# A two-layer feature-crossing network in nine tiles: layer 1 regrouped into 4 features by 32 hidden rows, the loads and their order changed

## The chip, the cores and the metric

The kernel runs on the 8 cores of one Trainium2 chip. Each core takes 256 of the 2048 samples and needs nothing from the others. The metric is the device time in microseconds of the slowest core.

## The reference

39 embedding rows of 16 numbers per sample are gathered, crossed in two layers, summed over the 16 numbers and put through a small tower:

```python
e = jnp.stack([tbl_0[ids[:, 0]], ..., tbl_38[ids[:, 38]]], axis=1)      # (2048, 39, 16)
def _cin_layer(h, h0, W, b):
    z = jnp.einsum('bhd,bmd->bhmd', h, h0)
    z = z.reshape(z.shape[0], -1, z.shape[-1])
    y = jnp.einsum('oc,bcd->bod', W, z) + b[None, :, None]
    return jax.nn.relu(y)
y0 = _cin_layer(h0, h0, W0, b0)                      # 128 rows of 39*39 products
next_hidden, direct0 = (y0[:, :64, :], y0[:, 64:, :])
direct1 = _cin_layer(next_hidden, h0, W1, b1)        # 128 rows of 64*39 products
result = jnp.sum(jnp.concatenate([direct0, direct1], axis=1), axis=-1)
h = jnp.concatenate([result, dense_ctx], axis=1)
h = jnp.maximum(h @ W_top1 + b_top1, 0.0)            # 208 -> 512
h = jnp.maximum(h @ W_top2 + b_top2, 0.0)            # 512 -> 256
y = h @ W_top3                                       # 256 -> 1
```

## The kernel before

**Tiles and slots.** A core's 256 samples are cut into nine tiles of 16, seven times 32, and 16 samples (L20); 32 samples by 16 numbers are the 512 columns of a full tile. Work runs in nine slots (t = 0 to 8). In slot t the kernel does layer 1 of tile t ("p" jobs), layer 0 of tile t+1 ("q" jobs) and prepares the features of tile t+2 (the "x" job). The order of a slot is written out in ORDER (L55): q0 q1 p0 p1 q2 p2 q3 p3 p4 x p5 to p9, fourteen jobs and the x job. A job is two chunks of 128 rows by 512 columns, q3 a single one with a short rest.

**Layer 0.** TensorE adds pairs of features with a 0/1 matrix (`broadcast`, L652), ScalarE squares the sums (`squares`, L469), and TensorE weighs the squares (`weigh`, L664) into `y0p`. ScalarE evicts `y0p` three times (`layer0_out`, L480): hidden rows into both halves of `y2`, a PSUM tensor, and the direct rows into `r0`.

**Layer 1.** Chunk by chunk the product of two features with 64 hidden rows each is formed on VectorE (`product`, L563): `xb`, feature rows spread over 64 partitions, times `y2`. TensorE weighs it into `y1p`, ScalarE evicts that into `r1` (`layer1_out`), VectorE sums over the 16 numbers (`sum_direct1`, L580).

**Whole and split.** A job is weighed "whole", as float32, or "split": ScalarE copies the high part rounded into `zh` (L540), VectorE or GpSimd subtracts it from `z` into `zl` (`split_low`, L329), and TensorE multiplies high by high weights, high by low weights and low by high weights. Which jobs are whole and which of the subtractions GpSimd does is fixed by lists for slots 0 to 2, 3 to 5, 6 to 7 and 8 (L69 to L77). VectorE does a subtraction two jobs after the product, TensorE weighs five jobs after it (LAG). There are seven buffers of `z`, `zh` and `zl`.

**Features.** GpSimd gathers a tile's rows from the table three slots ahead, ten gathers per full tile, one behind each product (L437 to L440). SP stores them to the DRAM tensor `feature_rows` (`store`), fetches them back by feature into `xf` (`fetch`), and spreads them over partitions into `xb` (`load`, L379: two loads per p job, each behind the product that last read the place). On SP's queue tile u's twenty loads come first, with the store of tile u+2 behind the eighth pair, and the fetch of tile u+2 behind the last. The x job: ScalarE rounds `xf` into `xt` (`x_high`), VectorE (tiles up to 5) or GpSimd (from tile 6) forms the low part (`x_low`, L339) in front of product p8.

**Around it.** Weights of layer 0 are prepared in the first 25 us, with eight warm-up matmuls (L738) behind; the tower's first 240 columns are done inside slot 8, the last 16 at the end.

Of the kernel before, what the change touches and what calls it, by code (L numbers as in the profile page):

```python
# [152 lines left out]


# [684 lines left out]
```

## Time and profile before

| | us |
|---|---|
| runs (3) | 268.13, 269.33 (median), 270.86 |
| profiled execution, its own time | 271.0 |
| its span, first to last instruction, slowest core (3) | 269.2 |
| spans of cores 0 to 3 | 268.5, 267.9, 266.0, 269.2 |
| spans of cores 4 to 7 | 254.7, 254.7, 252.5, 256.7 |
| busy on core 3: TensorE, VectorE, GpSimd, ScalarE | 205.5, 188.1, 156.9, 133.5 |

The profile shows one execution; busy time is the time in which an engine had an instruction under way. "Idle before" is what an engine stood waiting directly ahead of a group of instructions, with the work that released it. The chain of work that ended last is followed back from the last instruction, at each step to what released it. PE is TensorE, PEld its weight loads, DVE VectorE, ACT ScalarE, POOL GpSimd, SP the queue that issues most transfers. Slots can be told apart by `sum_direct1`, which runs once per slot.

### The profile page before, as it was taken

What the parts mean: (1) busy time and instruction counts of PE and PEld (TensorE: products, weight loads), DVE (VectorE), ACT (ScalarE), POOL (GpSimd) and SP (SyncE); (2) the same over time, 40 slices, a digit from 0 to 9 for tenths busy, and PEclk for the clock granted to TensorE, in tenths of its full rate; (3) what the DMA queues carried; (4) which work ended last, traced back from release to release, by engine and by line L of the source; (5) the groups of instructions that cost most, each with busy time, mean ns of one, the idle gap of its engine ahead of it and who ended that gap; (6) DMA issues with size and microseconds to landing.
All of it is one profiled execution on the core that took longest, in us unless ns stands there. A gap on an engine that the chain in (4) does not pass through costs nothing.

```text
span 269.2 us, 2493 instructions; the slowest of 8 cores (252.5 to 269.2 us)
## 1 busy us (share of the span) xinstructions
PE 205.5 (76%) x771; PEld 144.3 (54%) x771; DVE 188.1 (70%) x187; ACT 133.5 (50%) x178; POOL 156.9 (58%) x113
## 2 busy tenths in 40 slices
PE   0044307598995999799589971799869999997996
PEld 0033206477662665476266640577457867764986
DVE  2013004689996996899299975589987999996911
ACT  1101006677815660973085808446845777463812
POOL 3777720447764556348479987955985376364400
PEclk9996755799999999999959998599959999999999
DMA  5383446579689999999999599969999999992000
GB/s 128 75 217 54 91 99 155 163 181 222 128 178 218 228 226 239 251 245 241 237 242 240 87 221 225 229 124 209 228 233 244 223 237 236 235 216 89 0 2 0
DMA packets 34243, 47.77 MB, mean 177 GB/s; under 512 B 17453, under 2 KB 24268, under 8 KB 34230
## 3 DMA queue, kind: packets, MB, share of 16 engines
q1 hardware_dynamic: 31238, 45.51, 72.8%
q0 software_dynamic: 2560, 0.66, 3.2%
q10 hardware_dynamic: 432, 1.45, 1.7%
q8 instruction: 6, 0.10, 0.2%
q14 instruction: 7, 0.06, 0.1%
HBM read 46.82 MB, written 0.66 MB: 176 GB/s over the span
## 4 chain that ended last, share of the span: by engine, by line
PE 28%; DMA 20%; POOL 15%; issue 15%; DVE 10%; another core or an unknown queue 6%; ACT 5%; SPq 1%; ACTq 0%; DVEq 0%; POOLq 0%
DMA xf<-feature_rows 8%; POOL xg L422 7%; DVE z L572 7%; POOL zl L337 7%; DMA xg<-in_table,idx 6%; DMA feature_rows<-xg 6%; PE y1p L678 5%; PE y1p L697 4%; PE y1p L688 3%; PE y1p L690 3%; PE bb L660 3%; ACT zh L540 2%; PE y0p L678 2%; DVE zl L337 1%
## 5 line engine op out<-in xcount | busy, mean ns | idle before, releaser
L422 POOL DMA_INDIRECT xg<-in_table,idx x80 | 94.3, 1179 | 56.7 <-DVE z L572 39.7
L572 DVE TENSOR_TENSOR z<-xb,y 128x1024 f32<-128x1024 f32 (+1 forms) x90 | 96.5, 1097 | 8.3 <-PE y1p L697 5.0
L337 POOL TENSOR_TENSOR zl<-z,zh 128x1024 fp32r<-128x1024 f32 (+1 forms) x25 | 58.0, 2318 | 36.9 <-ACT zh L540 24.0
L337 DVE TENSOR_TENSOR zl<-z,zh 128x1024 fp32r<-128x1024 f32 (+1 forms) x48 | 67.2, 1401 | 9.2 <-ACT zh L540 5.9
L678 PE MATMUL y1p<-z,w1s 128*128 128x512 f32 (+1 forms) x164 | 69.7, 552 | 0.8 <-ACT r L496 0.8
L540 ACT ACTIVATE zh<-z 128x1024 fp32r<-128x1024 f32 (+1 forms) x49 | 46.4, 961 | 30.5 <-DVE z L572 29.8
L660 PE MATMUL bb<-xt,sel 103*128 103x512 f32 (+1 forms) x61 | 27.4, 529 | 37.1 <-ACT z L475 12.7
L678 PEld LDWEIGHTS y1p<-z,w1s 128*128 128x128 f32 x164 | 31.2, 193 | 21.2 <-issue 16.3
L688 PE MATMUL y1p<-zh,ph 128*128 128x512 f32 (+1 forms) x98 | 41.9, 433 | 0.0
L475 ACT ACTIVATE z<-bb 128x1024 f32<-128x1024 f32 (+2 forms) x35 | 29.5, 845 | 24.2 <-remote 15.9
L660 PEld LDWEIGHTS bb<-xt,sel 103*128 103x128 f32 x61 | 13.4, 235 | 48.1 <-issue 32.4
L690 PE MATMUL y1p<-zh,pl 128*128 128x512 f32 (+1 forms) x89 | 34.8, 396 | 0.0
L697 PE MATMUL y1p<-zl,ph 128*128 128x512 f32 (+1 forms) x89 | 28.4, 393 | 2.7 <-POOL zl L337 2.4
L477 ACT ACTIVATE zh<-bb 128x1024 fp32r<-128x1024 f32 (+2 forms) x33 | 28.6, 867 | 0.0
L688 PEld LDWEIGHTS y1p<-zh,ph 128*128 128x128 f32 x98 | 20.2, 206 | 7.1 <-issue 3.8
L467 ACT ACTIVATE xt<-xf 39x512 fp32r<-39x512 f32 (+1 forms) x9 | 5.2, 579 | 35.2 <-DMA xf<-feature_rows 35.2
L690 PEld LDWEIGHTS y1p<-zh,pl 128*128 128x128 f32 x89 | 18.5, 208 | 5.1 <-issue 1.7
L697 PEld LDWEIGHTS y1p<-zl,ph 128*128 128x128 f32 x89 | 16.6, 199 | 8.1 <-POOL zl L337 4.1
L688 PE MATMUL y0p<-zh,qh 128*128 128x512 f32 (+1 forms) x48 | 19.0, 400 | 0.0
L690 PE MATMUL y0p<-zh,ql 128*128 128x512 f32 (+1 forms) x48 | 18.2, 381 | 0.0
L334 DVE TENSOR_TENSOR zh<-z,zh 32x512 fp32r<-32x512 f32 (+1 forms) x9 | 6.4, 709 | 16.8 <-ACT zh L477 16.5
L732 PE MATMUL bb<-qt,pairs 128*39 128x128 f32 x14 | 3.0, 405 | 16.1 <-issue 16.1
(73 smaller groups left out, 157.8 us busy)
## 6 DMA issues: line engine op xcount, KB each, us to landing
xb<-feature_rows SPq DMA_DIRECT2D x140, 256.0 KB
xb<-feature_rows SPq DMA_DIRECT2D x40, 128.0 KB
xg<-in_table,idx POOLq DMA_INDIRECT x80
w1s<-in_w ACTq DMA_DIRECT2D x2, 640.0 KB
feature_rows<-xg SPq DMA_DIRECT2D x7, 80.0 KB, 3.4
t1s<-in_t SPq DMA_DIRECT2D x1, 512.0 KB
t2s<-in_t SPq DMA_DIRECT2D x1, 512.0 KB
xf<-feature_rows SPq DMA_DIRECT2D x6, 78.0 KB
```

The costliest lines, as they stand in the source:

```text
L334: engine.tensor_tensor(zh[at], z[at], zh[at].bitcast(F32), ALU.subtract).then_inc(s_lo, 1)
L337: engine.tensor_tensor(zl[at], z[at], zh[at].bitcast(F32), ALU.subtract).then_inc(s_lo, 1)
L422: pool.indirect_dma_start(xg[:, k, :], None, table, bass.IndirectOffsetOnAxis(idx[:, k:k + 1], 0))\
L475: last = act.activation(z[at], added, ACT.Square)
L477: last = act.activation(zh[at], added, ACT.Square)
L540: act.activation(zh[at], z[at], ACT.Copy).then_inc(s_hi, 1)
L572: dve.tensor_tensor(z[at], xb[:, job[1], :, c], y2[:, t % 2, c].unsqueeze(1).to_broadcast([P, 2, cols(t)]), ALU.mult).then_inc(s_prod, 1)
L660: mm = pe.matmul(sums(t, job)[:, j, 0:cols(u)], sel[:, c * P:(c + 1) * P], xt[:, u % NX, 0:cols(u)], start=True, stop=True)
L678: mm = pe.matmul(y[:, c0], (qw if job[0] == "q" else w1s)[:, c, :], z[:, k, j, c0], start=(c == 0), stop=False)
L688: pe.matmul(y[:, c0], wh[:, c, :], high, start=(c == 0), stop=False)
L690: pe.matmul(y[:, c0], wl[:, c, :], high, start=False, stop=False)
L697: mm = pe.matmul(y[:, c0], (wl if last else wh)[:, c, :], zl[:, k, j, c0], start=False, stop=last)
```

## The change

Layer 1's rows are grouped otherwise: a chunk holds four features by 32 hidden rows (XG, HB), ten chunks for the first 32 hidden rows and ten for the second (v = 0, 1). A feature now is spread over 32 partitions, and the same `xm` serves both halves: a tile takes four loads (tile 0 eight) into one of two buffers, in place of twenty loads into one. The 40th, padded feature is left out of the weighing by using 96 of 128 rows of that chunk.

`y2` must hold 32 hidden rows four times over. ScalarE writes a rounded copy into `yhl` and all 128 rows into `r0`, VectorE writes the low part into the other half of `yhl` (`y_low`, behind product p8), and TensorE spreads both with a 0/1 matrix into `y2` (`spread`, one matmul for each v).

SP's order is: store and fetch of tile u, then the loads of tile u-1. The gathers of a slot stand behind p0 to p7, two behind each of the first two. In slot 0 all jobs but q3 are whole, from slot 1 on p0, p4 and p8 (in the last p0 and p2). GpSimd subtracts p1, p3, p5 and p7 in slots 1 to 5, four in slots 6 and 7, as before three in the last. `z` has nine buffers, `zh` and `zl` six, used by split jobs alone. The warm-up matmuls are gone. The tower's early part uses other PSUM space.

```diff
-NP1 = (F + 1) // 2
+XG, HB = 4, 32
+NG1 = FPAD // XG
+NV = H0 // HB
+NP1 = NV * NG1
+LEFT = P - (FPAD - F) * HB
...
 GATHER_AHEAD = 3
-POOL_FROM = 3
-POOL_FIRST = [("q", 2), ("p", 3), ("p", 5), ("p", 7)]
-POOL_LOW = [("q", 0), ("p", 0), ("q", 2), ("p", 5), ("p", 7)]
+GATHERS_AT = (0, 0, 1, 1, 2, 3, 4, 5, 6, 7)
+POOL_FROM = 1
+POOL_LOW = [("p", 1), ("p", 3), ("p", 5), ("p", 7)]
+POOL_LATE = [("q", 1), ("p", 0), ("p", 3), ("p", 5), ("p", 7)]
 POOL_LAST = [("p", 1), ("p", 4), ("p", 7)]
...
-WHOLE_EARLY = [("p", 0), ("p", 1), ("p", 2), ("p", 4), ("p", 5), ("p", 6), ("p", 8)]
-WHOLE_FIRST = [("p", 0), ("p", 2), ("p", 4), ("p", 8)]
-WHOLE_LATE = [("p", 2), ("p", 4), ("p", 8)]
+WHOLE_EARLY = [job for job in ORDER if job != LAST_Q]
+WHOLE = WHOLE_LATE = [("p", 0), ("p", 4), ("p", 8)]
...
-NZ = 7
+NZ = 9
+NS = 6
 NX = 3
-WARM = 8
-WARM_AT = 4
...
-            def load(u, n):
-
-                if u >= 1:
-                    sp.wait_ge(s_prod, N_PROD[u - 1, ("p", n)])
-                for m in range(2):
-                    two = rows(u).rearrange("(f k s) d -> f k (s d)", f=FPAD // 2, k=2)[2 * n + m:2 * n + m + 1, :, :]
-                    sp.dma_start(xb[m * H0:(m + 1) * H0, n, :, 0:cols(u)], two.to_broadcast([H0, 2, cols(u)]))\
-                      .then_inc(s_load[n], 16)
+            def load(u):
+
+                if u >= 2:
+                    sp.wait_ge(s_prod, N_PROD[u - 2, LAST_P])
+                for part, (g0, g1) in enumerate(load_parts(u)):
+                    for m in range(XG):
+                        one = rows(u).rearrange("(g m s) d -> m g (s d)", g=NG1, m=XG)[m:m + 1, g0:g1, :]
+                        sp.dma_start(xm[m * HB:(m + 1) * HB, u % 2, g0:g1, 0:cols(u)],
+                                     one.to_broadcast([HB, g1 - g0, cols(u)])).then_inc(s_load[u][part], 16)
 
             turn(0, range(NG[0]))
             store(0)
             turn(1, range(TURN_AT[0]))
-            for u in range(NT):
+            sp.wait_ge(s_store[0], 16)
+            load(0)
+            turn(1, range(TURN_AT[0], NG[1]))
+            store(1)
+            sp.wait_ge(s_store[1], 16)
+            for u in range(2, NT):
+                store(u)
+                sp.wait_ge(s_store[u % 2], 16 * (u // 2 + 1))
+                fetch(u)
+                load(u - 1)
...
                 act.wait_ge(s_main, N_MAIN[u - 1, LAST_Q])
-                if u >= 2:
-                    act.wait_ge(s_prod, N_PROD[u - 2, LAST_P])
                 if u >= 1:
+                    act.wait_ge(s_y2, NV * u)
+                    act.wait_ge(s_ylo, u)
                     act.wait_ge(s_red0, u)
                 c = slice(0, cols(u))
-                act.activation(y2[0:H0, u % 2, c], y0p[0:H0, c], ACT.Relu, bias=bias0[0:H0, :])
-                act.activation(y2[H0:P, u % 2, c], y0p[0:H0, c], ACT.Relu, bias=bias0[0:H0, :]).then_inc(s_y2, 1)
-                act.activation(r0[H0:P, c], y0p[H0:P, c], ACT.Relu, bias=bias0[H0:P, :]).then_inc(s_r0, 1)
+                act.activation(yhl[hidden, c], y0p[hidden, c], ACT.Relu, bias=bias0[hidden, :])
+                act.activation(r0[:, c], y0p[:, c], ACT.Relu, bias=bias0[:, :]).then_inc(s_r0, 1)
...
-                dve.tensor_tensor(z[at], xb[:, job[1], :, c], y2[:, t % 2, c].unsqueeze(1).to_broadcast([P, 2, cols(t)]),
-                                  ALU.mult).then_inc(s_prod, 1)
+                dve.tensor_tensor(z[at], xm[:, t % 2, 2 * j:2 * j + 2, c],
+                                  y2[:, v, c].unsqueeze(1).to_broadcast([P, 2, cols(t)]), ALU.mult).then_inc(s_prod, 1)
+
+            def y_low(u):
+
+                dve.wait_ge(s_r0, u + 1)
+                c = slice(0, cols(u))
+                dve.tensor_tensor(yhl[direct, c], r0[hidden, c], yhl[hidden, c].bitcast(F32), ALU.subtract)\
+                   .then_inc(s_ylo, 1)
...
+            def spread(u, v):
+
+                pe.wait_ge(s_ylo, u + 1)
+                if u >= 1:
+                    pe.wait_ge(s_prod, N_PROD[u - 1, ("p", (v + 1) * NJV - 1)])
+                pe.matmul(y2[:, v, 0:cols(u)], sel[:, (NQ + v) * P:(NQ + v + 1) * P], yhl[:, 0:cols(u)],
+                          start=True, stop=True).then_inc(s_y2, 1)
```

## Rows read from the trace of the kernel before

**Rows 1.** Span and mean granted TensorE clock of two cores.
```profile
core 3: 269.2 us, clock 0.909
...
core 4: 254.7 us, clock 0.943
```

**Rows 2.** Chain of work that ended last, core 3: start us, us, what.
```profile
25.20 15.83 another core or an unknown queue
```

**Rows 3.** The page's DMA issues: name, queue, count, KB of each.
```profile
xb<-feature_rows SPq DMA_DIRECT2D x140, 256.0 KB
```

**Rows 4.** Slots 1 to 8, core 3: length, PE, PEld, DVE, ACT, POOL; PEclk, DMA share, GB/s.
```profile
72.20:95.70 23.50, 20.67 (x66) 12.07 (x65) 20.76 (x21) 12.20 (x16) 13.62 (x10) 1.00 0.92 195
95.70:121.40 25.70, 23.44 (x77) 14.25 (x76) 22.26 (x22) 14.68 (x19) 12.54 (x10) 1.00 1.00 241
121.40:151.50 30.10, 25.50 (x81) 16.80 (x80) 23.63 (x21) 15.88 (x20) 22.92 (x14) 0.89 1.00 227
151.50:182.30 30.80, 21.44 (x67) 14.13 (x66) 21.96 (x19) 14.34 (x19) 24.14 (x16) 0.83 0.86 181
182.30:210.60 28.30, 25.06 (x83) 17.26 (x82) 24.90 (x18) 17.92 (x22) 19.50 (x10) 0.88 1.00 229
210.60:230.90 20.30, 20.30 (x88) 14.92 (x87) 19.79 (x19) 15.41 (x23) 13.17 (x7) 1.00 1.01 236
230.90:247.90 17.00, 15.64 (x60) 9.90 (x58) 14.83 (x18) 8.24 (x11) 8.49 (x4) 1.00 0.76 184
247.90:263.60 15.70, 15.70 (x99) 14.30 (x99) 8.73 (x14) 7.37 (x15) 2.87 (x2) 1.00 0.00 1
```

**Rows 5.** Waits, core 3: who waited for whom, us in total, times, longest.
```profile
ACT xt L467 <- DMA xf<-feature_rows: 35.2, 5, 9.7
...
DVE xt L343 <- ACT xt L467: 11.0, 4, 5.1
```

**Rows 6.** The same chain as rows 2, in slots 1 and 2.
```profile
87.40 8.73 DMA xg<-in_table,idx
96.15 7.25 DMA feature_rows<-xg
103.42 4.46 DMA xf<-feature_rows
```

**Rows 7.** VectorE's groups, slots 1 to 5, core 3: busy us, mean ns, idle before.
```profile
L572 DVE TENSOR_TENSOR z<-xb,y 128x1024 f32<-128x1024 f32 x51 | 60.9, 1215 | 8.1 <-PE y1p L697 5.0 <-issue 1.7 <-PE y0p L697 0.4
L337 DVE TENSOR_TENSOR zl<-z,zh 128x1024 fp32r<-128x1024 f32 x27 | 44.6, 1653 | 5.9 <-ACT zh L540 5.5 <-ACT zh L477 0.3
...
L343 DVE TENSOR_TENSOR xt<-xf,xt 39x512 fp32r<-39x512 f32 x3 | 2.1, 685 | 10.7 <-ACT xt L467 10.7
```

**Rows 8.** The same chain, TensorE's instructions at the half and the full clock.
```profile
199.03 0.43 PE y1p L690
...
203.53 0.47 PE y1p L697 x2
...
216.03 1.72 PE y1p L678 x4
```

**Rows 9.** The same chain, ahead of the first product.
```profile
42.31 4.56 PE y0p L678 x12
...
47.48 0.44 ACT y L489
```

**Rows 10.** ScalarE's copies, groups of the whole span, core 3.
```profile
L540 ACT ACTIVATE zh<-z 128x1024 fp32r<-128x1024 f32 x38 | 39.5, 1055 | 24.5 <-DVE z L572 24.0
```

**Rows 11.** VectorE's subtractions on core 4, slots 1 to 5 (57.6 to 195.3 us).
```profile
L337 DVE TENSOR_TENSOR zl<-z,zh 128x1024 fp32r<-128x1024 f32 x27 | 38.9, 1439 | 5.8 <-ACT zh L540 4.6 <-ACT zh L477 1.1
```

**Rows 12.** GpSimd's groups, slots 3 to 5 (121.4 to 210.6 us), core 3.
```profile
L337 POOL TENSOR_TENSOR zl<-z,zh 128x1024 fp32r<-128x1024 f32 x14 | 34.1, 2439 | 14.7 <-ACT zh L540 7.8 <-ACT zh L477 6.7
L422 POOL DMA_INDIRECT xg<-in_table,idx x23 | 29.0, 1262 | 5.9 <-issue 4.2 <-DVE z L572 1.1
L343 POOL TENSOR_TENSOR xt<-xf,xt 39x512 fp32r<-39x512 f32 x2 | 3.4, 1698 | 0.1
```

More of the change, by code:

```diff
@@ L116, in order, with load_parts, parts @@
     return ORDER_FIRST if t == 0 else ORDER
+def load_parts(u):
+    return ((0, 2), (2, NG1)) if u == 0 else ((0, NG1),)
+def parts(job):
+    return [(c, k0, slice(0, LEFT if job[0] == "p" and c % NG1 == NG1 - 1 else P)) for k0, c in enumerate(chunks(job))]
 def tile_of(t, job):
@@ L128 @@
 ZI = {tj: i for i, tj in enumerate(ZJ)}
+FIRST_JOB = [min(i for i, tj in enumerate(ZJ) if tj[0] == t) for t in range(NT)]
 def count_upto(chosen):
@@ L198, in selections @@
     sel[LOW_AT:LOW_AT + F] = sel[0:F]
+    for v in range(NV):
+        for row in range(P):
+            h = v * HB + row % HB
+            sel[h, (NQ + v) * P + row] = sel[H0 + h, (NQ + v) * P + row] = 1
     return sel
@@ L399, in _ @@
                     sp.dma_start(bt2s[:, :], bt2_d).then_inc(s_top, 16)
[L400 to L412 removed]
+            load(NT - 1)
             for part, columns in enumerate((slice(0, EARLY), slice(EARLY, B))):
@@ L626, in _ @@
                         x_low(dve, t + 2)
+                    if n == Y_LOW_AT and t + 1 < NT:
+                        y_low(t + 1)
                     if n == Y1_AT + 2 and t >= 1:
@@ L630, in _ @@
                         sum_direct0(0)
-                    if n == Y0_AT + 2 and t + 1 < NT:
+                    if n == Y_LOW_AT and t + 1 < NT:
                         sum_direct0(t + 1)
@@ L666, in weigh @@
                 k, c0 = i % NZ, slice(0, cols(u))
+                if not whole(t, job):
+                    ks = SI[t, job] % NS
                 y, wh, wl = (y0p, qh, ql) if job[0] == "q" else (y1p, ph, pl)
@@ L676, in weigh @@
                         pe.wait_ge(s_prod, N_PROD[t, job])
-                    for j, c in enumerate(chunks(job)):
-                        mm = pe.matmul(y[:, c0], (qw if job[0] == "q" else w1s)[:, c, :], z[:, k, j, c0], start=(c == 0), stop=False)
+                    for c, k0, r in parts(job):
+                        mm = pe.matmul(y[:, c0], (qw if job[0] == "q" else w1s)[r, c, :], z[r, k, k0, c0],
+                                       start=(c == 0), stop=(job[0] == "p" and c == NP1 - 1))
                     mm.then_inc(s_main, 1)
@@ L694, in weigh @@
                     pe.wait_ge(s_lo_v, N_LO_V[t, job])
-                for j, c in enumerate(chunks(job)):
-                    last = job[0] == "p" and c == NP1 - 1
-                    mm = pe.matmul(y[:, c0], (wl if last else wh)[:, c, :], zl[:, k, j, c0],
-                                   start=False, stop=last)
+                for c, k0, r in parts(job):
+                    mm = pe.matmul(y[:, c0], wh[r, c, :], zl[r, ks, k0, c0],
+                                   start=False, stop=(job[0] == "p" and c == NP1 - 1))
                 mm.then_inc(s_main, 1)
@@ L735, in _ @@
             pe.wait_ge(s_qt, 1)
-            pe.wait_ge(s_piece[0][WARM_AT], 16)
-            for _ in range(WARM):
-                pe.matmul(bb[:, NB - 1, 0, :], sel[:, 0:P], sel[:, 0:C], start=True, stop=True)
             for tj in HEAD:
```

133 lines of the change are left out of this document (69 added, 64 removed).

## The prediction

> **What bounds the kernel now.** I read the list of cores first [rows 1]. Core 3, one of the first four, ends last at 269.2 us; core 4 runs the same instructions in 254.7 us. The chain of work that ended last shows where core 3 loses that: from 25.20 to 41.03 us ScalarE waits for something outside the core's own records [rows 2]. By the code ahead of the first squares (L505 to L507) this is the two bias loads. The change neither adds nor removes them, so I carry the 15.8 us over.
>
> Then the page's list of issues [rows 3]: a 32-sample tile takes 20 loads of 256 KB, 5.2 MB, seven times over, and the two 16-sample tiles half of that. I cut the trace at each `sum_direct1` into slots and took busy time by stretch [rows 4]; the DMA share there is 0.86 to 1.01 in slots 1 to 6. Slots 1 to 5 last 23.5, 25.7, 30.1, 30.8 and 28.3 us, together 138.4; slots 6, 7 and 8 last 20.3, 17.0 and 15.7. VectorE is busy 22.3 us in slot 2 and 19.8 in slot 6, so slot 6 is bound by TensorE and VectorE together, while in slots 3, 4 and 5 VectorE does nothing for 6.5, 8.8 and 3.4 us.
>
> The waits name the reason [rows 5]: ScalarE waits 35.2 us for the rows by feature (`xf`), and behind it VectorE stands 11.0 us at `x_low`, in front of its products p8 and p9. The chain of slots 2 and 3 is a ring [rows 6]: gather issued, 8.73 us until the rows have landed, 7.25 us for the store, 4.46 us for the fetch, then `x_high`, `x_low`, the last products and the gather that waits for them. Each leg of the ring is long because it queues behind broadcast loads.
>
> **The change, part by part.**
>
> *Loads.* Each tile now moves 4 loads of 32 x 10 x 2 KB, 2.6 MB in place of 5.2. At the 241 GB/s of slot 2 [rows 4] that is 11 us of a slot of over 20. They write the other half of `xm`, so they have a whole slot of lead, and SP issues store and fetch ahead of them. The legs of the ring then have empty queues, and the fetch of tile u, which is due in slot u-2, can start when the gathers of slot u-3 are done. I take the 11.0 us of VectorE's idle time and what follows from it as gone. The cover is that lead; if GpSimd is late with the gathers it goes, and this is a rival below.
>
> *The spread of y2.* Per tile it adds `y_low` on VectorE and two matmuls on TensorE, and drops one of three ScalarE operations. `y_low` has the shape class of `x_low` (512 columns, two SBUF operands): 0.69 us [rows 7]. A matmul on rounded operands takes 0.235 us at full clock [rows 8], so the two are 0.5. Only ahead of the first product does the whole chain lie bare: there ScalarE's second eviction, 0.44 us from 47.48 on, releases it [rows 9]. Now `y_low` (half width, about 0.4) and a matmul at the half clock (up to 0.43, [rows 8]) come between: +0.9 us with the hand-overs. In later slots `y_low` stands on VectorE behind product p8 and waits for `r0`. ScalarE gets there by a copy (1.06 us, [rows 10]) and two evictions, VectorE since p7 by a product and a subtraction (1.2 each, [rows 7]), in slots 1 to 3 by `x_low` too: about the same. Behind a late `y_low` stand p9 and, by the spread, p0 of the next slot. I take nothing, and at worst 0.5 a slot.
>
> *Buffers and warm-up.* `z` gets nine buffers for seven, and `zh` and `zl` six that only split jobs use, eleven of fourteen: both wait less than now, which I price at nothing. The eight warm-up matmuls go. On core 3 the first whole matmuls took 4.56 us for twelve half-width ones [rows 9], 0.38 each, so the clock had fallen back during ScalarE's wait in any case: 0.
>
> *Fewer jobs whole.* A whole chunk costs TensorE two matmul instructions of 0.43 us, a split one three of 0.235 [rows 8]: 0.86 against 0.71. TensorE's slot in slots 1 to 5 is then 12 x 0.43 for the six whole chunks, 42 x 0.235 for fourteen split ones, 18 x 0.235 for layer 0, and ten more (rest, seven broadcasts, two spreads) x 0.235: 5.2 + 9.9 + 4.2 + 2.4 = 21.6 us. In slots 1 and 2 it was 22.4. TensorE doesn't bind unless it falls to the half clock, at which every one of these is nearly double (0.43 for a matmul of 0.235). In slot 0 whole jobs replace split ones, TensorE's sum stays (16.8 against 16.9 us with half-width products), and VectorE and ScalarE get lighter; I take 0 there, between -2 and +2.
>
> *VectorE.* Slots 1 to 3: the busy time of slot 2, in which GpSimd subtracted nothing, is 22.3 us [rows 4]; the subtractions stay six; `y_low` adds 0.7: 23.0. Now GpSimd subtracts in these slots as well. What that does to VectorE shows in its own subtractions: the 27 of slots 1 to 5 have a mean of 1.65 us, where a product of the same shape takes 1.215 [rows 7]. I lay the excess, 11.8 us, on the three slots in which GpSimd subtracts too: 3.9 a slot; the products, which take their second operand from PSUM, show none. Core 4 has a mean of 1.44 [rows 11], 2.0 a slot. I take 2.5, and as bounds 0 and 4.8 (four GpSimd subtractions of 2.44, [rows 12], each in the way for half its length). Slots 1 to 3: 25.4 us each. Slot 5, with `x_low` on GpSimd, 24.8.
> The Trainium skill (SBUF — State Buffer, section Who interferes with whom) says that a VectorE instruction with two SBUF inputs contends with a GpSimd instruction that reads SBUF, and that the later one is blocked until the first is done. By that rule, with every GpSimd subtraction met once at its middle, VectorE pays the upper bound, 4.8 us, in each of five slots, and the sum ends 11.5 us higher, at 275; the trace agrees in kind (subtractions lengthened, products not) and shows 2.0 to 3.9 a slot.
>
> *GpSimd.* Ten gathers and four subtractions per slot in slots 1 to 4. A gather takes 1.26 us and 0.18 of issue, a subtraction 2.44, an `x_low` 1.70 [rows 12]: 14.4 + 9.8 = 24.2, in slot 4 with `x_low` 25.9, and some gaps: 26.5. So slot 4 is GpSimd's. In slots 1 and 2, which had gathers alone, it goes from about 14 to 24 us: it stands right under VectorE there.
>
> *Later slots.* In slot 6 VectorE has one more subtraction (1.2), `y_low` (0.7) and 0.5 more of collisions: 19.8 becomes 22.2, and the slot 20.3 becomes 22.2: +1.9. Slot 7, of half-width layer 0, +1.0. Slot 8 two narrow spreads, +0.3. ScalarE gets four more copies of 1.06 us in slots 1 and 2, where it is busy 12.2 and 14.7 us [rows 4]; at 19 of 25 us it stays hidden.
>
> **Sum.** Slots 1 to 5: 3 x 25.4 + 26.5 + 24.8 = 127.5, against 138.4: -10.9. Slot 6 +1.9, slot 7 +1.0, slot 8 +0.3, head +0.9. Together -6.8 us. The profiled execution's own time is 271.0, so 264.2; the median of the runs shown is 269.3, from which it would be 262.5. I predict 263.5, between them.
>
> **Rivals.**
>
> *A, the forecast:* VectorE with its collisions and GpSimd bound the slots at about 25.5 us; 258 to 268 us. Chance 0.42.
>
> *B, the two engines hardly collide:* with the starved queues gone GpSimd works between VectorE's subtractions. Slots 1 to 5 then take 23.0: 115, -23.4, with the other terms -19.3: 250 us. Core 4's fewer collisions speak for it, GpSimd's 24.2 us of its own against it. Chance 0.17.
>
> *C, the head's wait goes:* only core 3's half of the chip has it, and lighter loads of tile 0 (half the bytes) might shorten it. By 269.2 against 254.7 that is up to 14.5 us: 249. The bias loads are issued at the start, long before tile 0's, which speaks against it. Chance 0.08.
>
> *D, the rows by feature stay late:* store(u) waits for GpSimd's gathers, and a GpSimd with 24 us of work in a 25 us slot hands them over late. If half of the 11.0 us remains, 269 us. The chain before runs through GpSimd's gathers as much as through the DMA. Chance 0.16.
>
> *E, slower: GpSimd and VectorE hold each other up.* Before, slots 3 to 5 with ten or five gathers and four subtractions took 29.7 us on the mean; the change puts that load into slots 1 and 2 as well, with a subtraction more on VectorE in slots 3 to 5. If their length came from this and not from the fetch, slots 1 to 5 take up to 148.7, +10.3 and with the other terms +14.4: up to 284, more likely about 276. It decides where the mean of slots 1 to 5 passes 26.9 us: (138.4 - 4.1) / 5. For it speaks that the chain of slot 4 lies on GpSimd, against it the idle VectorE behind `xf`. Chance 0.17.
>
> **Chances and range.** A measurement of this kernel can tell about 1%, 2.7 us. A lies below 266.6 but for a small part, B and C wholly, D in about a third: faster 0.69. D's middle and the edges of A and E: same 0.14. E: slower 0.17. The range goes from B's and C's 250 to 273, just into E, which leaves some 2 in 10 outside; A alone would be 258 to 268.
>
> **What would show it.** In the changed kernel DMA busy share should fall to about half in slots 1 to 5, ScalarE's wait for `xf` from 35.2 to under 8 us, slots 1 to 5 should be 25 to 26.5 us apart, measured at product p0. VectorE's subtractions should have a mean of 1.5 to 1.7 us, the products stay at 1.215. Under D `xf` waits stay above 15 us; under E VectorE's subtractions go above 1.9 us or GpSimd is busy without a gap for whole slots. The prediction is wrong if slots 1 and 2 are longer than 27 us, or if TensorE sits at the half clock in them.

## The result, and the profile after

| | kernel before | changed kernel |
|---|---|---|
| median of the compared runs, us | 269.56 (268.13 to 270.86, 4 runs) | 300.26 (299.61 to 300.79, 4 runs) |
| profiled execution, span of the slowest core, us | 269.2, core 3 | 298.8, core 6 |

The ratio is 1.114, with a 95% interval of 1.108 to 1.120. The change costs 30.7 us where I forecast a gain of 6, and the time lies far outside my range. The mechanism is that of rival E (GpSimd and VectorE hold each other up), but beyond the upper end that I gave it, 284 us, and far beyond its likelier 276. An execution in which one half of the cores is granted a lower clock takes longer whatever the kernel, and of e4 below there are only such ones, so e4 is read on core 1, of the other half.

The list of cores of the changed kernel; before, core 4 was 14.5 us ahead of core 3 [rows 1]:

```profile
core 3: 296.3 us, clock 0.923
core 4: 294.7 us, clock 0.861
core 6: 298.8 us, clock 0.862
```

That lead is gone: core 4 went from 254.7 to 294.7 us, core 3 from 269.2 to 296.3.

The page of the changed kernel, its busy shares, chain, costliest groups and DMA issues:

```profile
PE 218.2 (73%) x800; PEld 158.2 (53%) x800; DVE 215.7 (72%) x192; ACT 133.8 (45%) x174; POOL 174.1 (58%) x119
DVE 39%; PE 27%; POOL 11%; DMA 10%; issue 9%; ACT 3%; SPq 1%; ACTq 0%; POOLq 0%
...
L360 DVE TENSOR_TENSOR zl<-z,zh 128x1024 fp32r<-128x1024 f32 (+1 forms) x47 | 68.9, 1470 | 18.0 <-ACT zh L506 10.7
...
L705 PE MATMUL y<-yhl,sel 128*128 128x512 f32 (+1 forms) x18 | 9.4, 534 | 33.2 <-DVE yhl L610 33.2
...
xm<-feature_rows SPq DMA_DIRECT2D x28, 640.0 KB, 15.2
```

The loads did become 28 of 640 KB in the place of 140 of 256 KB [rows 3]. The chain lies on VectorE (39%), and TensorE stands 33.2 us in front of the spread, for `y_low` (L610), an operation that the change adds.

Busy time by stretch, slots 1 to 7 of core 6, cut as in [rows 4] (length; PE, PEld, DVE, ACT, POOL; TensorE's clock, DMA share, GB/s):

```profile
77.10:110.60 33.50, 24.96 (x89) 17.62 (x88) 30.34 (x23) 15.57 (x19) 23.93 (x16) 0.89 0.81 153
110.60:142.90 32.30, 24.30 (x81) 17.14 (x80) 28.31 (x23) 16.24 (x21) 23.01 (x15) 0.81 0.54 81
142.90:175.20 32.30, 24.80 (x85) 17.45 (x85) 29.04 (x23) 16.12 (x21) 23.01 (x15) 0.86 0.52 89
175.20:205.50 30.30, 24.53 (x83) 17.02 (x82) 26.65 (x22) 16.34 (x21) 23.84 (x15) 0.85 0.49 84
205.50:231.20 25.70, 22.01 (x76) 15.51 (x75) 23.15 (x22) 16.06 (x21) 11.81 (x5) 0.89 0.59 78
231.20:254.40 23.20, 20.76 (x85) 14.90 (x83) 21.92 (x22) 12.74 (x19) 10.35 (x5) 0.95 0.53 123
254.40:276.40 22.00, 17.30 (x61) 12.02 (x59) 16.22 (x17) 6.32 (x10) 9.59 (x4) 0.84 0.00 0
```

Slots 1 to 5 sum to 154.1 us against 138.4. Together the eight slots are 23.8 us longer, the head 4.9 (first `sum_direct1` at 77.1 instead of 72.2), and the rest 0.9: 29.6, the difference of the spans. In slots 1 to 4, GpSimd subtracts between ten gathers, and VectorE is busy 28.6 us on the mean. In slot 5, where GpSimd subtracts as often but has no gathers left, it is busy 23.2. The DMA share is 0.49 to 0.59 in slots 2 to 5. In slots 1 to 4 neither VectorE nor TensorE waits for a transfer: the engines' own time sets these slots.

VectorE's groups in slots 1 to 4 of core 6 (77.1 to 205.5 us), by form:

```profile
L603 DVE TENSOR_TENSOR z<-xm,y 128x1024 f32<-128x1024 f32 x40 | 47.8, 1214 | 0.3
L360 DVE TENSOR_TENSOR zl<-z,zh 128x1024 fp32r<-128x1024 f32 x25 | 43.8, 1751 | 13.3 <-ACT zh L506 8.8 <-ACT zh L568 4.5
L357 DVE TENSOR_TENSOR zh<-z,zh 32x512 fp32r<-32x512 f32 x4 | 9.6, 2408 | 0.1
L610 DVE TENSOR_TENSOR yhl<-r,yhl 64x512 fp32r<-64x512 f32 x4 | 8.8, 2206 | 0.1
L366 DVE TENSOR_TENSOR xt<-xf,xt 39x512 fp32r<-39x512 f32 x3 | 5.6, 1864 | 0.1
```

Products, whose second operand lies in PSUM, keep their 1.214 us. Every kind of subtraction, with both operands in SBUF, has a longer mean than alone (about 1.22 us for the large ones, 0.69 for the three small kinds). Timelines of slot 2 show how (start, us, then the idle time before in brackets). First VectorE:

```profile
112.42 2.02 DVE L357 TENSOR_TENSOR zh<-z,zh 32x512 fp32r<-32x512 f32 x1
114.47 3.48 DVE L603 TENSOR_TENSOR z<-xm,y 128x1024 f32<-128x1024 f32 x3
117.99 1.86 DVE L366 TENSOR_TENSOR xt<-xf,xt 39x512 fp32r<-39x512 f32 x1
...
122.27 2.71 DVE L610 TENSOR_TENSOR yhl<-r,yhl 64x512 fp32r<-64x512 f32 x1
...
137.61 3.07 DVE L360 TENSOR_TENSOR zl<-z,zh 128x1024 fp32r<-128x1024 f32 x1 [2.65 <-ACT zh L506]
```

Then GpSimd's four subtractions, and TensorE behind `y_low`:

```profile
111.50 2.39 POOL L360 TENSOR_TENSOR zl<-z,zh 128x1024 fp32r<-128x1024 f32 x1
...
116.92 2.37 POOL L360 TENSOR_TENSOR zl<-z,zh 128x1024 fp32r<-128x1024 f32 x1
...
121.95 2.49 POOL L360 TENSOR_TENSOR zl<-z,zh 128x1024 fp32r<-128x1024 f32 x1
...
137.16 2.44 POOL L360 TENSOR_TENSOR zl<-z,zh 128x1024 fp32r<-128x1024 f32 x1
```

```profile
116.46 1.88 PE L724 MATMUL y1p<-z,w1s 128*128 128x512 f32 x4
125.04 0.80 PE L705 MATMUL y<-yhl,sel 128*128 128x512 f32 x1 [6.70 <-DVE yhl L610]
...
126.48 0.63 PE L734 MATMUL y1p<-zh,ph 128*128 128x512 f32 x1
...
130.93 0.39 PE L735 MATMUL y1p<-zh,pl 128*128 128x512 f32 x1
```

Each of GpSimd's four subtractions meets one VectorE instruction with two SBUF operands, and that one ends shortly after GpSimd's: `x_low` at 119.85 behind 119.29, `y_low` at 124.98 behind 124.44, the large subtraction at 140.68 behind 139.60. However long GpSimd's still had to run, the small ones end 0.54 to 0.56 us behind it, somewhat less than their own 0.69, as if VectorE's instruction did next to nothing until the other is done, and then ran. Then TensorE, which has stood 6.70 us for `y_low`, runs matmuls of 0.63 us instead of 0.39 until about 130 us, at the lower of its two clock levels.

### The profile page after: what moved, and what is told of

The parts are those of the page before. It is cut to its first block, busy times and chain, and to the rows that moved or that the text cites. A ratio compares the mean times of both kernels' runs of the same rounds, so it can differ in the third digit from the quotient of the medians.

```text
span 298.8 us, 2422 instructions; the slowest of 8 cores (294.6 to 298.8 us)
## 1 busy us (share of the span) xinstructions
PE 218.2 (73%) x800; PEld 158.2 (53%) x800; DVE 215.7 (72%) x192; ACT 133.8 (45%) x174; POOL 174.1 (58%) x119
## 4 chain that ended last, share of the span: by engine, by line
DVE 39%; PE 27%; POOL 11%; DMA 10%; issue 9%; ACT 3%; SPq 1%; ACTq 0%; POOLq 0%
DVE z L603 17%; DVE zl L360 10%; POOL xg L443 10%; DMA xm<-feature_rows 7%; PE y1p L734 5%; PE y1p L735 5%; DVE yhl L610 4%; DVE zh L357 4%; PE y1p L741 4%; PE y1p L724 4%; PE bb L696 3%; ACT zh L506 2%; DVE xt L366 2%; PE y L705 2%; DVE hta L620 2%
## 5 line engine op out<-in xcount | busy, mean ns | idle before, releaser
L603 DVE TENSOR_TENSOR z<-xm,y 128x1024 f32<-128x1024 f32 (+1 forms) x90 | 96.2, 1096 | 16.6 <-DMA xm<-feature_rows 15.3
L568 ACT ACTIVATE zh<-z 128x1024 fp32r<-128x1024 f32 (+1 forms) x57 | 56.7, 999 | 101.4 <-DVE z L603 100.1
L360 POOL TENSOR_TENSOR zl<-z,zh 128x1024 fp32r<-128x1024 f32 (+1 forms) x31 | 72.0, 2324 | 43.4 <-ACT zh L568 32.5
L360 DVE TENSOR_TENSOR zl<-z,zh 128x1024 fp32r<-128x1024 f32 (+1 forms) x47 | 68.9, 1470 | 18.0 <-ACT zh L506 10.7
L724 PE MATMUL y1p<-z,w1s 128*128 128x512 f32 (+2 forms) x132 | 55.0, 545 | 3.2 <-ACT r L524 3.2
L734 PE MATMUL y1p<-zh,ph 128*128 128x512 f32 (+1 forms) x114 | 51.3, 453 | 0.0
L735 PE MATMUL y1p<-zh,pl 128*128 128x512 f32 (+1 forms) x114 | 47.0, 416 | 0.0
L696 PE MATMUL bb<-xt,sel 103*128 103x512 f32 (+1 forms) x61 | 26.4, 515 | 14.9 <-DVE xt L366 12.9
L503 ACT ACTIVATE z<-bb 128x1024 f32<-128x1024 f32 (+2 forms) x35 | 29.3, 841 | 17.7 <-PE bb L696 17.6
L741 PE MATMUL y1p<-zl,ph 128*128 128x512 f32 (+1 forms) x114 | 36.9, 407 | 0.0
L724 PEld LDWEIGHTS y1p<-z,w1s 128*128 128x128 f32 (+1 forms) x132 | 26.4, 203 | 19.1 <-issue 11.0
L705 PE MATMUL y<-yhl,sel 128*128 128x512 f32 (+1 forms) x18 | 9.4, 534 | 33.2 <-DVE yhl L610 33.2
L741 PEld LDWEIGHTS y1p<-zl,ph 128*128 128x128 f32 x114 | 23.5, 211 | 5.1
L696 PEld LDWEIGHTS bb<-xt,sel 103*128 103x128 f32 x61 | 14.4, 246 | 21.2 <-issue 18.6
L741 PE MATMUL y0p<-zl,qh 128*128 128x512 f32 (+1 forms) x42 | 13.8, 413 | 11.7 <-DVE zl L360 11.7
L357 DVE TENSOR_TENSOR zh<-z,zh 32x512 fp32r<-32x512 f32 (+1 forms) x9 | 14.2, 1574 | 7.8 <-ACT zh L506 7.6
```

The lines of the kernel that those rows point to most:

```text
L357: engine.tensor_tensor(zh[to], z[at], zh[to].bitcast(F32), ALU.subtract).then_inc(s_lo, 1)
L360: engine.tensor_tensor(zl[to], z[at], zh[to].bitcast(F32), ALU.subtract).then_inc(s_lo, 1)
L503: last = act.activation(z[at], added, ACT.Square)
L568: act.activation(zh[split_used((t, job))], z[used((t, job))], ACT.Copy).then_inc(s_hi, 1)
L603: dve.tensor_tensor(z[at], xm[:, t % 2, 2 * j:2 * j + 2, c], y2[:, v, c].unsqueeze(1).to_broadcast([P, 2, cols(t)]), ALU.mult).then_inc(s_ ...
L696: mm = pe.matmul(sums(t, job)[:, j, 0:cols(u)], sel[0:KX, c * P:(c + 1) * P], xt[:, u % NX, 0:cols(u)], start=True, stop=True)
```

## The experiments

I suspected three things: the late loads of tile 1, the place of the spreads, and GpSimd's subtractions, which the expectations call theory C. Slot lengths are the distances between the starts of `sum_direct1` on the slowest core (for e4 on core 1). "Sum" is that of slots 1 to 5.

| kernel | us | slots 1 to 5 | sum |
|---|---|---|---|
| before | 269.6 | 23.5 25.7 30.1 30.8 28.3 | 138.4 |
| changed | 300.3 | 33.5 32.3 32.3 30.3 25.7 | 154.1 |
| e1: tile 1's loads earlier | 303.2 | 32.3 32.3 32.3 30.3 25.9 | 153.1 |
| e2: spreads later | 296.9 | 31.8 31.8 31.9 32.4 29.2 | 157.2 |
| e3: none on GpSimd, seven whole | 264.9 | 24.8 24.0 25.1 24.2 25.1 | 123.2 |
| e5: GpSimd fills instead | 267.5 | 27.1 24.1 23.9 29.5 25.0 | 129.7 |
| e6: all ten on VectorE | 281.3 | 31.5 28.0 27.2 27.3 25.4 | 139.4 |
| e9: two on GpSimd | 285.8 | 27.8 29.3 29.1 26.4 25.7 | 138.2 |
| e7: e3 and e2 together | 259.5 | 25.8 23.2 23.2 26.3 23.5 | 122.0 |
| e4: before, with the new lists | 283.0 (core 1: 270.3) | 30.3 27.4 30.3 31.8 27.3 | 147.0 |
| e8: before, none on GpSimd | 265.5 | 26.4 22.5 28.6 23.6 23.8 | 124.8 |
| e10: e7, late slots too | 255.5 | 27.1 24.1 23.2 26.3 22.8 | 123.4 |

**e1, tile 1's loads earlier.**

```diff
             sp.wait_ge(s_store[1], 16)
+            load(1)
...
-                load(u - 1)
+                if u > 2:
+                    load(u - 1)
```

> The changed kernel with the loads of tile 1 issued right behind the landing of its own store, ahead of the store and fetch of tile 2. In the changed kernel VectorE waited 15.3 us for these loads ahead of slot 1. Theory H (the order on SP's queue causes that wait): the loads are issued some 7 us sooner (about 35 instead of 42.7 us), the wait falls to 6 to 9 us and the kernel to 292 to 294 us, from 300.3. Rival (the wait is set by the transfer rate, the eight cores loading at once): the loads land as late as before, 298 to 301 us. Slots 2 to 5 stay at 30 to 32 us under both.

303.2 us, one run: no gain, and outside both expectations. VectorE's wait for `xm` is gone, but on core 4, the slowest, ScalarE now waits 8.9 us for the rows by feature that used to be fetched ahead of the loads, and the first `sum_direct1` comes at 80.7. What is moved ahead is paid there by what is pushed back. On core 6 it comes at 73.6 instead of 77.1, and the seven cores other than core 4 take 294.3 to 298.4 us, as in the changed kernel (294.6 to 298.8). Slots 1 to 4 are 32.3, 32.3, 32.3 and 30.3, so what makes them long is not at the head.

**e2, spreads later.**

```diff
-Y_SPREAD_AT = (0, 3)
+Y_SPREAD_AT = (2, 4)
```

> The changed kernel with the two spread matmuls two and one job later in TensorE's order: behind the layer-0 sums of q0 and q1 and the weighing of p5 and p6. In the changed kernel TensorE stood 6.7 us in each of slots 1 to 4 at the first spread, waiting for y_low, and ran at the half clock (0.43 us a matmul) afterwards. Theory S (this stop of TensorE lengthens the slot, as the squares of q0 and q1 and what hangs on them are late): slots 2 to 5 fall by 3 to 5 us each, the kernel to 280 to 286 us. Theory C (VectorE is the bound, with its subtractions blocked by GpSimd's): TensorE's stop was slack, the slots fall by under 1 us, 296 to 300 us.

296.9 us, 3 less. VectorE's idle time in slots 1 to 4 falls from about 14 to 10.5 us, but its groups there (76.0 to 203.9 us, core 4) show that it now stands longer in front of GpSimd:

```profile
L357 DVE TENSOR_TENSOR zh<-z,zh 32x512 fp32r<-32x512 f32 x4 | 13.4, 3360 | 0.1
```

The small subtraction of q3 (L357) takes 3.36 us, 1 more than in the changed kernel, and slots 1 to 4 sum to 127.9 us against 128.4. The room that the spread left was filled by longer blocks: TensorE's standing at the spread is a consequence there, not the bound. The gain lies in slot 7 (17.2 instead of 22.0), where few instructions of GpSimd are left; slot 5 is 3.5 longer.

**e3, no subtraction on GpSimd in slots 1 to 5.** p1, p3, p5 and p7 are multiplied whole there; the rest of the change stays.

```diff
-POOL_LOW = [("p", 1), ("p", 3), ("p", 5), ("p", 7)]
+POOL_LOW = []
-WHOLE = WHOLE_LATE = [("p", 0), ("p", 4), ("p", 8)]
+WHOLE = [("p", 0), ("p", 1), ("p", 3), ("p", 4), ("p", 5), ("p", 7), ("p", 8)]
+WHOLE_LATE = [("p", 0), ("p", 4), ("p", 8)]
```

> The changed kernel with p1, p3, p5 and p7 whole in slots 1 to 5 too, so that GpSimd subtracts nothing there; VectorE's own work stays as it is. Theory C (collisions between GpSimd's and VectorE's subtractions cost 6 to 7 us a slot): VectorE's subtractions fall back to 1.22 us, slots 2 to 4 to 24 to 27 us, the kernel to 272 to 278 us. Theory S (TensorE's stop at the spread sets the slot): TensorE has 1.2 us more per slot, the stop stays, slots fall by at most 2 us, 292 to 300 us.

264.9 us: 35 less, slots of 24 to 25, and more of a gain than the 272 to 278 that I expected. VectorE's groups, slots 1 to 5 of core 7:

```profile
L361 DVE TENSOR_TENSOR zl<-z,zh 128x1024 fp32r<-128x1024 f32 x31 | 38.5, 1241 | 11.0 <-ACT zh L569 5.6 <-ACT zh L507 5.4
L611 DVE TENSOR_TENSOR yhl<-r,yhl 64x512 fp32r<-64x512 f32 x5 | 4.4, 875 | 0.2
L358 DVE TENSOR_TENSOR zh<-z,zh 32x512 fp32r<-32x512 f32 x5 | 3.4, 683 | 0.2
L367 DVE TENSOR_TENSOR xt<-xf,xt 39x512 fp32r<-39x512 f32 x3 | 2.1, 686 | 0.1
```

These are the same instructions, so the two tables price the collisions of the changed kernel: 25 x (1751 - 1241) + 4 x (2408 - 683) + 4 x (2206 - 875) + 3 x (1864 - 686) ns = 28.5 us in four slots, 7.1 us a slot. (The 875 ns hold one `y_low` of 1.63 us beside GpSimd's `x_low`; the others take 0.69, and with that it would be 29.3.) This kernel also has less work for ScalarE and other work for TensorE, so it doesn't say alone that the subtractions' reading is the cause. The next three do.

**e5, GpSimd writes instead of subtracting.** Each of its subtractions becomes two fills of the same tile with zeros, behind the same waits, so that it is busy nearly as long. The low parts of those four jobs are left out of the result.

```diff
+            elif on_pool(t, job):
+                _, ks, ch, cc = split_used((t, job))
+                engine.memset(zl[:, ks, ch, cc].bitcast(F32), 0.0).then_inc(s_pad, 1)
+                engine.wait_ge(s_pad, N_LO_P[t, job])
+                engine.memset(zl[:, ks, ch, cc].bitcast(F32), 0.0).then_inc(s_lo, 1)
```

> The changed kernel, with each subtraction of GpSimd replaced by two fills of the same zl buffer with zero, in the same place and with the same waits, so the low parts of these jobs are left out. GpSimd then writes SBUF but reads nothing. Theory C (VectorE's two-input subtractions and GpSimd's block each other): VectorE's subtractions fall to 1.22 us, q3's, x_low and y_low to 0.69, slots 2 to 4 from 32.3 to 24 to 26 us, the kernel to 262 to 272 us, about as with seven jobs whole (264.9). Rival G (GpSimd's place in the chain, with ten gathers and four jobs on it, delays TensorE): slots stay above 29 us, the kernel above 285.

267.5 us. VectorE (77 to 195 us) and GpSimd (74.9 to 204.6 us) of core 3:

```profile
L366 DVE TENSOR_TENSOR zl<-z,zh 128x1024 fp32r<-128x1024 f32 x27 | 34.0, 1258 | 13.5 <-ACT zh L512 7.9 <-ACT zh L574 5.6
L616 DVE TENSOR_TENSOR yhl<-r,yhl 64x512 fp32r<-64x512 f32 x5 | 4.4, 875 | 0.2
```

```profile
L363 POOL MEMSET zl<- 128x1024 f32 x21 | 20.0, 953 | 1.2
```

GpSimd is busy 20 us in slots 2 and 3 (23 in the changed kernel), TensorE has the same matmuls, ScalarE the same copies, and the chain through `zl` is in its place. VectorE's subtractions are back at 1258 ns, and slots 2 and 3 at 24. So GpSimd's load and its place in the chain are not what costs; its reading of SBUF beside VectorE's is. The Trainium skill (SBUF — State Buffer, section Who interferes with whom) makes this distinction, between a GpSimd instruction that reads SBUF and one that only writes; the runs agree, 1751 against 1258 ns. In slot 4, at 29.5 us, TensorE stands 3.8 us for `x_low`, which GpSimd does from tile 6 on; what else makes it long I have not followed.

**e6, all ten subtractions on VectorE.** The jobs stay split; nothing is left out.

```diff
-POOL_LOW = [("p", 1), ("p", 3), ("p", 5), ("p", 7)]
+POOL_LOW = []
```

> The changed kernel with GpSimd's four subtractions of slots 1 to 5 moved to VectorE, everything computed. VectorE's own work rises by 4 x 1.14 = 4.6 us a slot, from 22.3 to 26.9, and nothing blocks it. Theory C: slots 1 to 5 at 27 to 29 us in place of 25.7 to 33.5, the kernel 280 to 290 us, faster than the changed kernel though its fullest engine has more to do. Rival G2 (a fuller VectorE only makes it worse): 300 us or more.

281.3 us. VectorE, slots 1 to 5 of core 3:

```profile
L360 DVE TENSOR_TENSOR zl<-z,zh 128x1024 fp32r<-128x1024 f32 x50 | 62.0, 1243 | 2.8 <-ACT zh L506 2.8
```

This is the plainest comparison: the same instructions as in the changed kernel, four a slot on another engine. VectorE gets 4 x 1.14 = 4.6 us of work more a slot (they start 1.14 us apart), and slots 1 to 4 are 14.4 us shorter (114.0 against 128.4); slot 5, without gathers, is the same (25.4 and 25.7). Beside the gathers, moving a subtraction to GpSimd cost more than doing it.

**e9, two instead of four.** e3 with p5 and p7 split and subtracted on GpSimd.

> Half the dose: the changed kernel with two jobs of slots 1 to 5 subtracted on GpSimd (p5, p7) instead of four, p1 and p3 multiplied whole, the spreads where the change put them. Theory C (each GpSimd subtraction holds VectorE up by its own reading): slots 1 to 5 sum to 123.2 with none and 154.1 with four; with two about 135 to 142, the time near 280, and VectorE's own subtractions a mean of about 1500 ns (1751 with four, about 1250 with none reading). Rival (it is a matter of the chain through the last jobs, p5 and p7 before q0's spread, or a threshold of VectorE being full): with two, either nearly all of the loss stays (over 290) or nearly all is gone (under 270).

285.8 us, slots 1 to 5 sum to 138.2. In slots 1 to 4 alone it is 98.1 with none, 112.5 with two and 128.4 with four: 14.4 and 15.9 for eight subtractions each, nearly a straight line, 1.8 to 2.0 us of slot for each GpSimd subtraction. Slot 5 hardly moves (25.1, 25.7, 25.7). Only part of it is seen in VectorE's own subtractions: their mean was 1300 ns here (1241 and 1751 with none and four), because with two the blocked instructions are `x_low` (1.87) and `y_low` (2.7 in slot 2), and behind `y_low` stand TensorE and the broadcasts. I expected about 1500 and missed that. The sum is within the 135 to 142 expected, the time is not the 280. And this execution is not a clean middle point: all eight cores were granted 0.82 to 0.84, less than any core of e3 or of the changed kernel (0.86 to 0.94), and from slot 5 on TensorE is busy without a gap at the lower clock:

```profile
186.70:212.40 25.70, 25.70 (x80) 17.09 (x79) 22.53 (x21) 15.58 (x19) 9.45 (x4) 0.81 0.73 125
```

Slot 8, which none of these edits touches, takes 18.5 us instead of 15.9, and in slot 3 TensorE is busy 27.3 of 29.1 us. In slots 1 and 2, where it is idle for over 4 us each, the sums are 48.8 with none, 57.1 with two and 65.8 with four: the same line.

**e4 and e8, the kernel before with other lists.** e4 gives it the lists of the change (four on GpSimd from slot 1 on, everything but p9 and q3 whole in slot 0), e8 takes GpSimd's subtractions out of slots 0 to 5. By the lists this makes seven p jobs whole in slots 3 to 5 instead of four, and gives VectorE one more large subtraction there.

```diff
 # e4
-POOL_FROM = 3
+POOL_FROM = 1
...
 # e8
-POOL_FROM = 3
+POOL_FROM = 6
```

> The kernel before with the changed kernel's lists alone: all whole in slot 0 (but p9, which must stay split there), p0, p4 and p8 whole from slot 1 on, GpSimd's subtractions from slot 1 on. Loads, order of SP, y2 stay as before. Theory C: slots 1 and 2 get the collisions, +4 to +6 us each over 23.5 and 25.7, slots 3 to 5 +1 to +2, the kernel 280 to 290 us from 269.6. Theory S: the lists cost little, 268 to 275 us, as the spread isn't there.

> The kernel before with the lists of its slots 0 to 2 (seven p jobs whole, GpSimd subtracts nothing) in slots 3 to 5 too. These took 30.1, 30.8 and 28.3 us. Reading X, my prediction's (half or more of the excess over 24 us is the late fetch of xf): they stay above 27 us, as the fetch ring is untouched, the kernel 263 to 268 us. Reading C (most of it came from GpSimd's subtractions): they fall to about 24 to 25.7 us like slots 1 and 2, the kernel to 253 to 258 us.

e4 took 283.0 us (281.1 to 283.3, three runs), core 1 of the profiled one 270.3 us. That core has its first `sum_direct1` at 58.1 us, without the wait of [rows 2], so its like before is not core 3 but cores 4 to 7 (57.6 to 59.2, spans of 252.5 to 256.7). Its VectorE in slots 1 to 5 (61 to 205 us):

```profile
L336 DVE TENSOR_TENSOR zl<-z,zh 128x1024 fp32r<-128x1024 f32 x30 | 52.5, 1749 | 6.7 <-ACT zh L476 4.6 <-ACT zh L539 2.1
L333 DVE TENSOR_TENSOR zh<-z,zh 32x512 fp32r<-32x512 f32 x5 | 13.0, 2592 | 0.2
```

The lists alone bring the changed kernel's mean of 1.75 us, on the old loads, and slots 1 to 5 sum to 147.0, against 134.9 to 139.0 on those four cores before and 154.1 on core 6 after: 8.0 of 15.1 us by one of them (core 7) and 12.2 of 19.2 by another (core 6) come with the lists. That the rest comes with `y_low`, a further instruction that can be blocked, and the order around it, is likely and not shown. The head stays at 58.1 us, so the lists have no part in what the change does there.

e8 took 265.5 us (264.5 and 266.6), some 4 less than before with the old loads and the old layout. VectorE and its waits, slots 1 to 5 of core 1, and the stretches of slots 3 and 6:

```profile
L337 DVE TENSOR_TENSOR zl<-z,zh 128x1024 fp32r<-128x1024 f32 x30 | 38.5, 1284 | 4.8 <-ACT zh L477 4.5
...
L343 DVE TENSOR_TENSOR xt<-xf,xt 39x512 fp32r<-39x512 f32 x3 | 2.1, 685 | 8.5 <-ACT xt L467 8.5
```

```profile
ACT xt L467 <- DMA xf<-feature_rows: 29.3, 5, 9.5
```

```profile
121.60:150.20 28.60, 24.56 (x71) 14.37 (x70) 21.32 (x21) 12.64 (x17) 13.32 (x11) 0.88 1.05 231
...
197.50:223.80 26.30, 21.64 (x79) 15.61 (x78) 21.59 (x20) 13.60 (x20) 12.94 (x6) 0.87 1.01 241
```

This is what my reading of [rows 4 to 6] lacked. VectorE still stands 8.5 us at `x_low`, of the 11.0 of before, the 5.2 MB a tile still move, and yet slots 3 to 5 take 75.9 us instead of 89.2 (89.3 on the same core before). So most of the excess of those three slots came from GpSimd's subtractions. But the fetch ring was there and was not cheap: the time of 265.5 is the one that my old reading expected (263 to 268), and not the 253 to 258 of the other. Slot 3 keeps 28.6 us, with ScalarE 9.5 us behind the fetch and TensorE then 4.0 us behind `x_low`, and slot 6 grows from 20.2 to 26.3 us on this core, with ScalarE waiting 6.0 us for the fetched rows, 0.9 before. Both readings were half right: taking the subtractions away gained 13.4 us in slots 3 to 5, and some of that was lost again to the fetch.

**e7, e10, e11, e12: towards a better kernel.** e7 is e3 with the spreads of e2. e10 also multiplies seven jobs whole in slots 6 and 7, with no GpSimd subtraction there. e11 is e7 with the early loads of e1, e12 is e10 with them.

```diff
-POOL_LOW = [("p", 1), ("p", 3), ("p", 5), ("p", 7)]
-POOL_LATE = [("q", 1), ("p", 0), ("p", 3), ("p", 5), ("p", 7)]
+POOL_LOW = POOL_LATE = []
-WHOLE = WHOLE_LATE = [("p", 0), ("p", 4), ("p", 8)]
+WHOLE = WHOLE_LATE = [("p", 0), ("p", 1), ("p", 3), ("p", 4), ("p", 5), ("p", 7), ("p", 8)]
-Y_SPREAD_AT = (0, 3)
+Y_SPREAD_AT = (2, 4)
```

> Seven jobs whole and nothing subtracted by GpSimd in slots 1 to 5 (264.9 us), and with it the spreads two and one job later. With slots at 24 to 25 us and VectorE's work at 22.3, TensorE's stop for y_low is the candidate for what is left. Theory S2: slots 1 to 5 fall by 0.5 to 1.5 us each, the kernel to 258 to 262 us. Theory V (VectorE and TensorE are simply full): no change, 264 to 266 us.

> The changed kernel with seven jobs whole and none on GpSimd in slots 1 to 7 (the late slots too), spreads two and four jobs in. With the late slots as the change had them the same kernel took 259.5, slot 6 23.3 and slot 7 17.0. Theory C: slot 6 loses its GpSimd subtractions and comes to 20 to 22, slot 7 stays within 0.5 of 17, so 257 to 259, some 11 below the kernel before. Rival: TensorE, which is busy 22.5 to 22.9 of 23.0 in slots 2 and 3, takes more whole passes badly in slot 6, and the time is 259.5 or above.

> The kernel with seven whole and later spreads (259.5), with the loads of tile 1 issued one tile earlier. There slot 1 takes 25.8 against 23.2 of slots 2 and 3, and its first product waits 2.8 for xm. Theory: without GpSimd's subtractions the transfer is the only thing that slot 1 waits for, so it comes to 23.5 and the time to 257 to 258. Rival: as in the first run of this kind, the 16 engines are simply full up to that point, and the earlier loads only push the fetch or the gathers back: 259 to 262.

> Both gains together: the changed kernel with seven jobs whole and none on GpSimd in slots 1 to 7, spreads two and four jobs in (255.5 so), and the loads of tile 1 issued one tile earlier. Theory: with GpSimd's subtractions gone slot 1 waits for the transfer of tile 1's products (27.1 long, and 23.7 where the loads were early), so it gives 2 to 3 more: 252.5 to 254. Rival: the slot that follows takes it back, since TensorE is busy 22.5 to 22.9 us of a slot of 23.2 and the whole sum of slots is near its work: 255 to 256.

e7 took 259.5 us. The spreads' place, worth 3 us beside GpSimd's subtractions, is worth 5 without them, and again not in slots 1 to 4 (98.4 against 98.1 in e3) but in slots 5 (23.5 for 25.1) and 7 (17.0 for 22.3). e10, expected at 257 to 259, took 255.5 us (254.3 to 257.2, four runs) against 269.9 of before: a ratio of 0.944, interval 0.935 to 0.953. Its stretches on core 2, slots 2, 3 and 6:

```profile
98.50:122.60 24.10, 24.10 (x75) 14.43 (x74) 22.01 (x23) 12.32 (x16) 13.72 (x12) 0.94 0.76 130
122.60:145.70 23.10, 23.10 (x76) 14.10 (x75) 21.75 (x22) 11.96 (x15) 12.32 (x10) 1.00 0.65 123
...
194.80:215.50 20.70, 20.64 (x75) 12.65 (x74) 19.42 (x22) 8.47 (x14) 0.64 (x1) 1.00 0.56 107
```

In these slots TensorE is busy practically without a gap, at or near the full clock: there it is the bound. Slots 1 and 4, of 27.1 and 26.3 us, are not of that kind. e11 took 256.7 in one run, its slot 1 23.7 against 25.8 of e7, as expected: without the collisions the early loads seem to pay, as far as one run of each can tell. e12's profiled execution took 255.3 and another 251.7. Its median of 256.1 includes a run of 281.2, with four cores at a clock of 0.78 to 0.80. Whether the early loads add anything to e10 is left open; its slot 1 is 22.9 against 27.1, but ScalarE waits 17.8 us for the fetched rows in front of it.

## Why the prediction was wrong

**The step that failed first is the collision term, "I take 2.5, and as bounds 0 and 4.8".** It measured 7.1 us a slot, above the upper bound. (That is the mean of slots 1 to 4; in slot 5 it is about 1.6, as most of GpSimd's four subtractions there run beside products.) Two things in its working were wrong. I let each GpSimd subtraction be in the way "for half its length". In slot 2 the four blocks cost 1.34 (L357), 1.18 (`x_low`), 2.02 (`y_low`) and 1.83 (L360), 6.4 us or 66% of GpSimd's 9.7. The blocked instructions start before the middle of GpSimd's subtraction: by the timeline 0.92, 1.07, 0.32 and 0.45 us behind its start. And I read the price from the 27 large subtractions only [rows 7], while q3's subtraction, `x_low` and now `y_low` were blocked as much; of the 28.5 us of slots 1 to 4, 15.8 are theirs.

**The second is the attribution of the idle time to the fetch ring**, "the 11.0 us of VectorE's idle time and what follows from it as gone". The wait did go: ScalarE's for the fetched rows fell from 35.2 us [rows 5] to 2.1. But e8 shows that with 8.5 us of VectorE's wait still there, slots 3 to 5 lose 13.3 of their 89.2 us when GpSimd stops subtracting. These slots were long mainly for another reason, and the change spread that reason to slots 1 and 2. What the ring cost beside it is open: e8's whole time fell by 4 us only, as slot 6 came to wait for the fetch. I had the question that decides this in rival E ("if their length came from this and not from the fetch") and gave it 0.17.

**The third is the spread of y2, "I take nothing, and at worst 0.5 a slot".** `y_low` itself is 0.69 us, as said. But on the mean of slots 1 to 4 it takes 2.2, three of the four 2.71, and TensorE waits for it 23.0 us in slots 1 to 4, falls to the lower clock level behind it, and brings the broadcast of the rest late. VectorE is idle 13.9 us in these four slots. Only a part of that hangs on the spread, and taking it away didn't pay: e2 removed 3.5 us of it, and slots 1 to 4 stayed as long (127.9 and 128.4).

Per slot, on the mean of slots 1 to 4: 28.6 us busy, of which 7.1 in blocks and 21.5 of work, and 3.5 idle, 32.1 in all. I had 23.0 of work, 2.5 and 0. The work was over-counted by 1.5 (in e3 VectorE is busy 21.9 us a slot, `y_low` included); what else the 22.3 of [rows 4] held I have not followed.

**The head, "+0.9",** was right in kind only under the wait of [rows 2] (core 3 has its first `sum_direct1` at 75.0 instead of 72.2, +2.8), and I didn't ask about the cores that don't have it. On core 6 the issues of SP and the first product of tile 1 read:

```profile
31.74 8.09 SPq L393 DMA_DIRECT2D feature_rows<-xg  x2
42.26 0.34 SPq L399 DMA_DIRECT2D xf<-feature_rows  x1
42.65 4.43 SPq L409 DMA_DIRECT2D xm<-feature_rows  x4
```

```profile
65.17 1.22 DVE L603 TENSOR_TENSOR z<-xm,y 128x1024 f32<-128x1024 f32 x1 [15.33 <-DMA xm<-feature_rows]
```

Four loads of 640 KB issued together land together, the first used 21.1 us after its issue. Before, core 6 had its first `sum_direct1` at 59.2 us, with a wait of 0.9 us for the loads, on pieces of 256 KB. Now it has it at 77.1. "So they have a whole slot of lead" is false for tile 1. Through this, rival C's gain could not have come either: where the wait for the biases is absent, the loads take its place. That smaller pieces would mend it was not tried.

**What held.** The DMA share is about half from slot 2 on (0.54, 0.52, 0.49, 0.59), though it is 0.81 in slot 1. TensorE's sum of 21.6 us is 22 to 25 with its slower stretches, and it didn't bind. GpSimd's 24.2 us is 23.0 in slots 2 and 3. The products stayed at 1.214. The sign by which it would be wrong, "slots 1 and 2 are longer than 27 us", is the one that came; rival E's sign, subtractions above 1.9 us, did not (1.75), because I had set it on the wrong group. The rule of the Trainium skill (SBUF — State Buffer, section Who interferes with whom), which I had put beside the sum with 275, was the better guide: the later one is blocked until the first is done, and the timelines of slot 2 agree. Even that sum, with each subtraction "met once at its middle", was too low.

## What to carry to other kernels

Before a subtraction is given to GpSimd, look at what VectorE has beside it: next to products from PSUM it cost VectorE nothing (products keep their 1.214 us, and slot 5 takes 25.7 us with four and 25.4 with none in e6), but next to instructions with two SBUF operands it cost 1.8 to 2.0 us of slot here, more than the 1.14 us that VectorE needs for it, and a whole multiplication on TensorE was cheaper than either. Price such blocks over every form of VectorE instruction; a small one that another engine waits for is the worst to have blocked. And where idle time and a lengthened engine stand in the same slots, take each away on the chip before the gain of either is booked.
